# Routing of the first chunk, and the front work of chunks two and three, done in the last attention head; chunks taken by batch

### What does this kernel compute?

```python
h = x + _attention(_rmsnorm(x, ln1_w), wq, wk, wv, wo)      # 16 heads of 16, softmax over 2048 keys
...
xf = _rmsnorm(h, ln2_w).reshape(-1, H)                       # 4096 tokens of 256
logits = xf @ gate_w.T                                       # 8 experts
rw, sel = jax.lax.top_k(logits, 2); rw = softmax(rw)
for e in range(8):
    we = sum(where(sel == e, rw, 0), -1)
    out += ((silu(xf @ w1[e].T) * (xf @ w3[e].T)) @ w2[e].T) * we[:, None]
```

### What was edited?

The buffers and semaphores of the routing move into a class `Routing`, which lives from the attention on, with its functions unchanged but for the new ones below. `qkv_stage` lays two of its buffers over the routing's, and `attention_stage` takes four of its buffers from an earlier stage. In the last head, after the values of a key tile, TensorE, VectorE and ScalarE run one step of `route(t)`: all of chunk 0, chunk 1 up to its turned normalized rows, chunk 2's attention turned and copied. Chunk 0's scatters go out there too. Chunks 0 to 3 are now batch 0, 4 to 7 batch 1, and pairs of experts' weights are loaded between the residual rows.

```diff
+class Routing:
+
+    FR = 3
+    GR = 4
+    SETS = 13
+    N_BOTH = 3
+    N_SHARE = 5
+    N_RT = 6
+    LOADS = 48
+
...
+        self.g = sb("g", [P, GR, TT, W])
+        self.work = work = sb("work", [P, (2 * KM + 2 * FR) * CH])
+        self.attT = work[:, 0:KM * CH].rearrange("p (k n) -> p k n", k=KM)
+        self.gT = work[:, KM * CH:2 * KM * CH].rearrange("p (k n) -> p k n", k=KM)
+        self.hc = work[:, 2 * KM * CH:(2 * KM + 2 * FR) * CH].rearrange("p (r t n) -> p r t n", r=FR, t=TT)
...
+    def where(self, c):
+        return c // self.NI, c % self.NI
+
+    def tile_of(self, c):
+        b, i = self.where(c)
+        return b * self.BT + i * TT
+
...
+    def rows(self, sp, c):
+        b, i = self.where(c)
+        r = c % self.FR
+        wait(sp, self.s_g, c - self.FR + 1)
+        sp.dma_start(self.hc[:, r], self.f_dram[b, i * CH:(i + 1) * CH, :].rearrange("(t p) e -> p t e", p=P)
+                     ).then_inc(self.s_f[r], 16)
+
...
+    def project(self, pe, c, h_ps, halves=(0, 1)):
+        wait(pe, self.s_aT, c + 1)
+        wait(pe, self.s_h, 2 * c)
+        for t in range(TT // 2 * halves[0], TT // 2 * (halves[-1] + 1)):
+            for k in range(KM):
+                last = self.nc.tensor.matmul(h_ps[:, t, :], self.attT[:, k, t * P:(t + 1) * P], self.wo[:, k, :],
+                                             start=(k == 0), stop=(k == KM - 1))
+        if halves[-1] == 1:
+            last.then_inc(self.s_wo, 1)
+
...
+    def take_attention_dve(self, dve, c, t1_ps):
+        wait(dve, self.s_t1, c + 1)
+        wait(dve, self.s_wo, c)
+        self.nc.vector.tensor_copy(self.attT[:, :, :], t1_ps[:, :, :]).then_inc(self.s_aT, 1)
+
+    def normalize_dve(self, dve, c):
+        wait(dve, self.s_rs, c + 1)
+        wait(dve, self.s_dev, c + 1)
+        wait(dve, self.s_sc[c % self.GR], 16 * 2 * TT * (c // self.GR))
+        for t in range(TT):
+            last = self.nc.vector.tensor_scalar(self.g[:, c % self.GR, t, 0:DM], self.hc[:, c % self.FR, t, :],
+                                                self.rs[:, t:t + 1], None, ALU.mult)
+        last.then_inc(self.s_g, 1)
+
+    def take_rows_dve(self, dve, c, t2_ps):
+        wait(dve, self.s_t2, c + 1)
+        wait(dve, self.s_lg, c)
+        for k in range(KM):
+            self.nc.vector.tensor_scalar(self.gT[:, k, :], t2_ps[:, k, :], self.ln2[:, k:k + 1], None, ALU.mult
+                                         ).then_inc(self.s_gT, 1)
+
...
+                routing.constants(sp)
+                for c in range(routing.FR):
+                    routing.rows(sp, c)
...
+                routing.tables(pool)
...
+                if not has_next:
+                    routing.scatter(pool, 0)
...
+            def route(t):
+                if t == 5:
+                    act.wait_ge(routing.s_set, routing.SETS)
+                    routing.roots(act, 0)
+                if t == 9:
+                    routing.exponent(act, 0)
+                    routing.roots(act, 1)
...
+                    if not has_next:
+                        route(t)
...
+            near, far = ring[:, 0], ring[:, 1]
+            far_rows = far.rearrange("p a (b n) -> p (a b) n", n=DM)
+
+            def route(t):
+                if t == 0:
+                    pe.wait_ge(routing.s_set, routing.SETS)
+                    pe.wait_ge(routing.s_w, routing.LOADS)
+                    pe.wait_ge(s_on, 2 * HP)
+                    for s in range(2):
+                        pe.wait_ge(s_free[s], KT * 2 * NP)
+                    routing.turn_attention(pe, 0, near)
+                if t == 1:
+                    routing.project(pe, 0, far_rows, (0,))
+                if t == 2:
+                    routing.project(pe, 0, far_rows, (1,))
+                if t == 3:
+                    routing.turn_attention(pe, 1, near)
+                if t == 4:
+                    routing.project(pe, 1, far_rows, (0,))
+                if t == 5:
+                    routing.project(pe, 1, far_rows, (1,))
+                if t == 7:
+                    routing.turn_rows(pe, 0, near)
+                if t == 8:
+                    pe.wait_ge(routing.s_h, 4)
+                    routing.logits(pe, 0, far[:, 0])
+                if t == 9:
+                    routing.turn_attention(pe, 2, near)
+                if t == 10:
+                    routing.ranks(pe, 0, far[:, 1])
+                if t == 12:
+                    pe.wait_ge(routing.s_aT, 3)
+                    routing.turn_rows(pe, 1, near)
...
                     values_of_last(k)
+                    if not has_next:
+                        route(t)
                     scores(n, par, k + 1, 0)
...
+            near, far = ring[:, 0], ring[:, 1]
+            far_rows = far.rearrange("p a (b n) -> p (a b) n", n=DM)
+
+            def route(t):
+                if t == 0:
+                    dve.wait_ge(routing.s_set, routing.SETS)
+                    dve.wait_ge(routing.s_w, routing.LOADS)
+                    routing.take_attention_dve(dve, 0, near)
+                if t == 2:
+                    routing.add(dve, 0, far_rows)
+                    routing.take_attention_dve(dve, 1, near)
+                if t == 4:
+                    routing.moments(dve, 0)
+                if t == 5:
+                    routing.normalize_dve(dve, 0)
+                if t == 6:
+                    routing.add(dve, 1, far_rows)
+                if t == 7:
+                    routing.take_rows_dve(dve, 0, near)
+                    routing.moments(dve, 1)
+                if t == 8:
+                    routing.choose(dve, 0, far[:, 0])
+                if t == 9:
+                    routing.take_attention_dve(dve, 2, near)
+                if t == 10:
+                    routing.shares(dve, 0)
+                    routing.places(dve, 0, far[:, 1])
+                if t == 11:
+                    routing.normalize_dve(dve, 1)
+                if t == 12:
+                    routing.take_rows_dve(dve, 1, near)
...
-            def where(c):
-                return c % 2, c // 2
...
-                for c in range(FR):
-                    front(c)
-                sp.wait_ge(s_set, SETS)
                 sp.dma_start(xg_dram[NE * REG:NE * REG + P, :], zero[:, :]).then_inc(s_clear, 16)
                 sp.dma_start(out[B * L:B * L + P, :], zero[:, 0:DM]).then_inc(s_clear, 16)
-                for c in range(NC - FR):
-                    front(c + FR)
-                for e in range(NE):
-                    expert_weights(e)
+                for c in range(FR, NC):
+                    routing.rows(sp, c)
+                    if c < FR + 4:
+                        expert_weights(2 * (c - FR))
+                        expert_weights(2 * (c - FR) + 1)
...
+                for c in range(1, NC):
+                    routing.scatter(pool, c)
...
+                routing.take_attention(act, 3, t1_ps)
+                for c in range(1, NC):
                     if c + 1 < NC:
+                        routing.normalize(act, c + 1)
+                    routing.exponent(act, c)
                     if c + 1 < NC:
+                        routing.take_rows(act, c + 1, t2_ps)
                     if c + 3 < NC:
+                        routing.take_attention(act, c + 3, t1_ps)
 
...
-                turn_attention(0)
-                project(0)
-                turn_attention(1)
-                project(1)
-                turn_rows(0)
-                turn_attention(2)
-                for c in range(NC):
-                    logits(c)
+                routing.project(pe, 2, h_ps)
+                routing.turn_attention(pe, 3, t1_ps)
+                for c in range(1, NC):
+                    routing.logits(pe, c, g_ps)
                     if c + 2 < NC:
-                        project(c + 2)
+                        routing.project(pe, c + 2, h_ps)
                     if c + 1 < NC:
-                        turn_rows(c + 1)
+                        routing.turn_rows(pe, c + 1, t2_ps)
                     if c + 3 < NC:
-                        turn_attention(c + 3)
-                    ranks(c)
+                        routing.turn_attention(pe, c + 3, t1_ps)
+                    routing.ranks(pe, c, rank_ps)
 
...
-                for c in range(2):
-                    add(c)
-                    moments(c)
-                for c in range(NC):
-                    choose(c)
+                for c in range(1, NC):
+                    if c == 1:
+                        routing.choose(dve, 1, g_ps)
+                        routing.add(dve, 2, h_ps)
+                        routing.moments(dve, 2)
+                    else:
+                        routing.choose(dve, c, g_ps)
                     if c + 2 < NC:
-                        add(c + 2)
-                        moments(c + 2)
-                    shares(c)
-                    places(c)
+                        routing.add(dve, c + 2, h_ps)
 ```

(169 more changed lines are left out.)

434 lines of the change are left out of this document (290 added, 144 removed).

### Where does the old version spend its time?

One profiled execution on the slowest core, in us unless ns is written; L12 is line 12 of the kernel. 1 busy time (PEld: TensorE's weight loads), 2 busy tenths in 40 slices (PEclk: granted clock), 3 DMA queues, 4 the chain that ended last, 5 costly groups with the idle time before them and its releaser, 6 DMA issues. The chain is left out here.

```text
span 3121.1 us, 48071 instructions
## 1 busy us (share of the span) xinstructions
PE 2852.5 (91%) x14250; PEld 1222.2 (39%) x14251; DVE 2463.4 (79%) x2883; ACT 1960.9 (63%) x3568; POOL 1033.3 (33%) x507
## 2 busy tenths in 40 slices
PE   8899899889877878999999999999999998499998
PEld 3334334334323431222222222222222226499997
DVE  4999999999999668888888888888888845344443
ACT  4765765656644335788787787878788785244443
POOL 4878879779774130000000000000000003522222
PEclk9999999999989987999999999999999998699999
DMA  2111111111111452111101111111101104633332
GB/s 69 34 51 55 40 52 58 35 54 51 34 51 47 132 178 41 32 42 42 40 23 33 41 42 42 39 35 42 42 25 33 37 1 146 219 50 48 48 49 36
DMA packets 125209, 169.40 MB, mean 54 GB/s; under 512 B 25552, under 2 KB 87760, under 8 KB 125008
## 3 DMA queue, kind: packets, MB, share of 16 engines
q1 hardware_dynamic: 110992, 148.19, 16.9%
q0 software_dynamic: 13440, 18.16, 3.5%
q10 hardware_dynamic: 576, 0.55, 0.1%
HBM read 125.80 MB, written 40.74 MB: 53 GB/s over the span
## 5 line engine op out<-in xcount | busy, mean ns | idle before, releaser
L1742 DVE TENSOR_REDUCE nmh<-ring 128x2 f32<-128x1024 f32 x1024 | 1196.0, 1219 | 180.1 <-PE ring L1619 179.7
L1600 ACT ACTIVATE prob<-s_ps 128x512 f32<-128x512 f32 x2048 | 1073.1, 603 | 283.0 <-PE s_ps L1640 282.9
L879 DVE TENSOR_TENSOR_SCAN h<-dA,state,bx 128x512 f32<-128x512 f32 x512 | 618.5, 1265 | 32.1 <-ACT dA L673 31.7
L413 POOL TENSOR_TENSOR bx<-u,bb 128x2048 f32<-128x2048 f32 x127 | 574.4, 4528 | 193.1 <-DVE h L879 193.1
L1640 PE MATMUL s_ps<-qs,ks 98*128 98x512 bf16 x2048 | 613.7, 387 | 17.6 <-issue 11.9
L1652 PE MATMUL acc<-prob,vst 128*32 128x512 f32 x4096 | 549.3, 608 | 0.2 <-ACT prob L1600 0.2
L673 ACT ACTIVATE dA<-dt,aneg 128x512 f32<-128x512 f32 x512 | 348.5, 691 | 270.8 <-DVE h L879 267.7
L742 PE MATMUL y_ps<-h,ident 128*128 128x512 f32 x1024 | 492.6, 626 | 0.0
L1640 PEld LDWEIGHTS s_ps<-qs,ks 98*128 98x128 bf16 x2048 | 149.3, 97 | 580.6 <-ACT prob L1600 475.1
L1619 PE MATMUL ring<-k,q 64*128 64x512 bf16 x2048 | 347.9, 395 | 27.8 <-DVE nmh L1742 19.6
L742 PEld LDWEIGHTS y_ps<-h,ident 128*128 128x128 f32 x1024 | 207.2, 202 | 232.8 <-issue 226.8
(11 more groups left out here) (253 smaller groups left out, 2486.9 us busy)
## 6 DMA issues: line engine op xcount, KB each, us to landing
bb<-b_rows SPq DMA_DIRECT2D x128, 256.0 KB, 3.1
q<-parts SPq DMA_DIRECT2D x256, 64.0 KB, 2.1
parts<-part SPq DMA_DIRECT2D x48, 256.0 KB, 2.5
qs<-parts SPq DMA_DIRECT2D x192, 64.0 KB, 2.8
ks<-parts SPq DMA_DIRECT2D x192, 64.0 KB, 2.9
xt<-slots_in SPq DMA_DIRECT2D x72, 133.0 KB, 2.1
k<-parts SPq DMA_DIRECT2D x256, 32.0 KB, 2.0
fo<-in_x SPq DMA_DIRECT2D x8, 512.0 KB, 4.3
```

Of the source, the lines that this page charges most:

```text
L413: nc.gpsimd.tensor_tensor(bx[:, n % BR], u[:, b], bb[:, n % RB, None, :].to_broadcast([P, KI, CH]), ALU.mult).then_inc(s_bx, 1)
L879: nc.vector.tensor_tensor_scan(h[:, n % HR, d, :], dA[:, d % 2, :], bx[:, n % BR, d, :], state[:, b, n, d:d + 1], ALU.mult, ALU.add).then_ ...
L1600: nc.scalar.activation(prob[:, k % PR, j, :], s_ps[:, tile % SR, :], ACT.Exp, scale=SC).then_inc(s_exp, 1)
L1742: nc.vector.tensor_reduce(nmh[:, slot, t, 2 * s:2 * s + 2], ring[:, s, :, :], AX.X, ALU.max, negate=True).then_inc(s_free[s], 1)
```

### What were the times without the change?

| what | value |
|---|---|
| time, median of 3 | 3145.12 us (3144.73 to 3145.34) |
| profiled execution: its time, its span | 3123.03 us, 3121.1 us |
| busy share of the span: PE, DVE, ACT, POOL | 91%, 79%, 63%, 33% |
| span of the last head's scores and values, about | 2542 to 2583 us |
| ScalarE busy from 2542 to 2585 us | 35.62 us |
| TensorE busy from 2542 to 2585 us | 36.65 us |
| first instruction of the mixture's stage | 2585.95 us |
| TensorE's first work in that stage, behind the load of `ln` | 2590.24 us |
| add and moments of the first chunk on VectorE | 2599.72 to 2603.25 us |
| first expert input tile, load issued | 2703.96 us |

### What did the forecast say?

Bound between last head and expert tiles: routing latency of one chunk, then GpSimd's scatters. Opening 11 to 14 us plus scatters 10.1 give 21 to 24 off; 22 off, head 13 on, 9 faster: 3136 us, range 3127 to 3147.

### Did it help?

Run time stayed within half a per cent, down by 0.28%.

The changed kernel takes 3135.51 us in the median of 20 executions, the kernel before 3144.93 us in the median of 20; the ratio is 0.9972, with a 95% interval of 0.9965 to 0.9979: about 9 us faster. That lies within 1 us of the forecast, yet not by the terms of its sum.

The account below looks back on a forecast made before the run.

Parts of the forecast that it names:

- The forecast's sum for the opening: Before the first remaining scatter: projection 3.7 or 6.2 us, turn 1.0, logits to scatter 11.9, second add and moments some 3.5.
- 20 to 23 us would pass from the stage's opening to its first scatter: Stage behind the last head: first scatter after 20 to 23 us in place of 34.1, 11 to 14 saved.
- an even queue of 64 scatters: GpSimd in the mixture's stage: 64 scatters at 1.26 us each, evenly; taking eight out saves 10.1 us.
- the head would grow by 13 us: Last head: 15 us of TensorE's turns, projections, logits and ranks hold up the scores, less slack: 13 us longer.
- slack: Last head: some 0.2 us a key tile is free and need not be paid by the added steps.
- VectorE's share: Last head: VectorE's part of the moved work runs while VectorE is otherwise idle; no size given.
- way to the other side: Steps wait for VectorE and ScalarE, head grows 26 us, weights delay later chunks: 3149 us; chance of slower 0.12.
- the sum of 9: Net for the kernel: 22 us off behind the barrier, 13 us on in the last head, 9 us faster.

Follow-up runs that it names:

- the second profile of the kernel before: The kernel before, with no edit, run and profiled again: median 3143.08 us, ratio 0.9999 (0.9990 to 1.0008); its profiled execution took 3140.02 us.

### Why the time came out as forecast, and which steps did not hold

The measured gain is the difference of two larger amounts. Against the second profile of the kernel before, the stretch from attention's last output to the first expert tile's load went from 138.8 to 113.8 us, 25.0 less, and the last head grew from 40.3 to 56.8 us, 16.5 more. That leaves 8.5 us; the timed kernels differ by 0.28% (0.21% to 0.35%), 8.8 us. That these two agree so well is partly chance. In another pair of profiles, of the kernel before with the new order of loads and the changed kernel with the old one, it is 19.9 us less and 16.6 more. Up to the last scatter the two pairs agree, 21 and 22 us less; they differ in what lies behind it.

The main cause is that one chunk fewer is routed behind the barrier. With chunk 0 alone routed in the head the kernel took 0.9973 of the time before, the whole change 0.9972. With the front work alone there, and all eight chunks finished behind the barrier, it took 0.9987 (0.9978 to 0.9996).

A smaller part is not work done in the head at all. The loads and tables that the stage's first work needs are now made during attention. Before, TensorE waited for the load of `ln` and began 5.2 us behind the last output; in the changed kernel it begins after 1.8 us. With chunk 0 alone in the head the stage opens with the same sequence of work as before, and its first scatter came 3.9 us sooner. So some 3.5 us of the gain go to these loads, an estimate from these profiles: no run moved them alone. The forecast's sum for the opening leaves this wait out without naming it.

- The forecast said that 20 to 23 us would pass from the stage's opening to its first scatter, in place of 34. It nearly held: counted from the last output it is 24.8 in place of 34.4 us, 9.6 less, just under the 11 to 14 forecast. The projection that opens the stage took 5.38 us, between the 3.7 and 6.2 us that the forecast allowed. TensorE's granted clock was 0.68 in it, 1.00 in the projection of 3.70 us and 0.59 in the one of 6.24 us of the kernel before.
- It said that an even queue of 64 scatters, 1.26 us apart, sets the end, so that eight fewer bring 10.1 us. This step failed. With chunk 0's scatters put back behind the barrier and its routing left in the head, the last scatter moved by 0.5 us, as GpSimd stood idle for over 20 us there. In the second profile of the kernel before it is the routing that paces the stage: 81 us for seven chunks, 11.6 us each, with 18 us of waiting on GpSimd. From the first to the last scatter behind the barrier it was 97.3 us there and is 85.6 after, 11.7 less (13.5 less in the other pair): about the time of one routed chunk, and close to the 10.1 us only because the two paces are close. The forecast took the queue from one profiled execution that was 22 us shorter than the median, and took its sum off the median. In that execution the seven chunks took 60 us, 8.6 each, and the queue did set the pace.
- A remainder of some 4 us lies behind the last scatter: the load of the first expert tile followed after 7.2 us before and 3.4 us after. It goes with the stepping described in the last section, which did not fall on the end of this one profile. In the other pair it is 2.3 us the other way, so it is not shown to be the change's doing.
- It said that the head would grow by 13 us, 15 us of TensorE's work less 0.2 us a key tile of slack. It grew by 16.5. The steps themselves came out near the forecast: with chunk 0's scatters alone taken out of the head it grew by 13.6 us. The other 2.9 us are two delays for which the forecast had no term, one of 1.5 us around a stretch in which TensorE's granted clock was 0.51, and one of 1.3 us at the end of the head whose cause is open. The slack was not spread evenly: half a projection of 1.83 us raised ScalarE's wait from 0.39 to 2.21 us and so had none. VectorE's share did run beside the attention, and chunk 0's scatters ended before the head's last output.
- In the first pair of profiles the two misses have opposite signs, some 3 us each: 25.0 us off in place of 22, 16.5 on in place of 13. That the sum of 9 came out is luck.
- The forecast's way to the other side, a head 26 us longer and residual rows held up behind the weights, did not come about. Putting the old order of loads back gave 0.9979 (0.9970 to 0.9988), and the new order alone in the kernel before 1.0003.

The front work of chunks 1 and 2, about half of what was moved, paid for itself and no more that these intervals can show: without it the head was 6.5 us shorter and the first scatter 5.7 us later.

### What carries over to other kernels?

Work moved ahead of a barrier into a loop in which two engines hand over to each other was paid here at nearly its full length, 13.6 us for 15 us of TensorE's work, even where the profile shows small gaps. It gains only what it takes out of the chain behind the barrier, here the time of one whole chunk; eight scatters that fit into idle time brought nothing. Loads that the stage behind a barrier waits for are worth moving first, as TensorE began 3.4 us sooner for them. Before an even queue is named as the bound, look whether its engine waits in a second execution: of eight profiles here the one that is 22 us shorter than the timed median was the only one in which the queue was even. Moving half as much gave the same time here.

### What did the runs show of the hardware?

In all profiles but the first one of the kernel before, there are stretches in the stage behind attention in which engines issue only at steps of 0.70 us or small multiples of it: TensorE in some, VectorE, ScalarE and SyncE together in others. The serial chain on VectorE that builds the table of tiles shows it best. First the second profile of the kernel before, then the first:

```profile
2710.40 0.18 DVE L2409 TENSOR_SCALAR tb<-tb 1x72 f32<-1x72 f32 x1 [1.18 <-issue]
2711.80 0.18 DVE L2410 TENSOR_SCALAR rowf<-exf 1x72 f32<-1x72 f32 x1 [1.22 <-issue]
2713.20 0.22 DVE L2411 TENSOR_TENSOR rowf<-rowf,tb 1x72 f32<-1x72 f32 x1 [1.21 <-DVE rowf L2410]
2713.91 0.20 DVE L2412 TENSOR_SCALAR rowf<-rowf 1x72 f32<-1x72 f32 x1 [0.48 <-DVE rowf L2411]
```

```profile
2684.02 0.19 DVE L2409 TENSOR_SCALAR tb<-tb 1x72 f32<-1x72 f32 x1
2684.24 0.19 DVE L2410 TENSOR_SCALAR rowf<-exf 1x72 f32<-1x72 f32 x1
2684.47 0.22 DVE L2411 TENSOR_TENSOR rowf<-rowf,tb 1x72 f32<-1x72 f32 x1
2684.72 0.34 DVE L2412 TENSOR_SCALAR rowf<-rowf 1x72 f32<-1x72 f32 x1
```

The same instructions stand 1.40 or 0.70 us apart in the one and about 0.23 in the other; from the last `row_in` to the end of the table it is 20.3 us against 6.5. The table took 6.3 to 6.5 us in the profiles of the changed kernel and of the two that only reorder loads, and about 20 with the scatters behind the barrier, with chunk 0 alone in the head and with the front work alone there. GpSimd keeps its 1.26 us through these stretches. What makes them is not settled. In the second profile of the kernel before, one ran from 2630 to 2640 us and the first load of a weight was issued at 2646.50, so these loads are not needed for it; and no change took the stretches away. The Trainium skill says on the page "NOTIFIC — the notification-queue block", section "Overflow: three behaviours, one of which stalls the engine", that the internal pipeline of the block which writes the engines' records always holds back what feeds it rather than lose a record; no run here shows whether that is at work.

The granted clock of TensorE fell from 1.00 to 0.50, the lower of its two levels (1.2 GHz in place of 2.4), for 3 to 4 us inside the last head in the three profiles in which chunk 0's scatters go out there, and stayed at 1.00 in the others. The scatters had not begun: in the changed kernel the clock fell at 2578.6 us and the first scatter went out at 2587.45. Nor does the work in the head ahead of the fall decide it. TensorE had been busy for 30.33 of 32.75 us there, and for the same 30.33 of 32.75 us in the run with the scatters behind the barrier, where the clock did not fall.

The scatters kept their pace beside a heavy load of the DMA engines: in the changed kernel the second to the eighth of a chunk go out 1.26 to 1.27 us apart, both in the head, at a mean DMA share of 0.28 (2587 to 2598 us), and beside the weights, at 1.06 (2627 to 2637 us). The Trainium skill's page "DMA: Bandwidth & Descriptors", section "SWDGE vs HWDGE vs iDMA", says that the descriptors of such DMAs are computed in software on GpSimd. The trace fits that: GpSimd is busy for 0.96 us with most of them.
